# Norms whose feature sums accumulate on TensorE, and a last layer without GpSimd

## The chip, the cores and the metric

The kernel runs on the eight cores of one Trainium2 chip as one program. Each core has its own 256 tokens of one of two batches and computes them to the end without talking to the others. The metric is the device time of the slowest core in microseconds (us). TensorE (PE in the rows) multiplies, VectorE (DVE), ScalarE (ACT) and GpSimd (POOL) work element by element, SyncE (SP) issues the DMAs.

## The reference, cut to what matters

Eight sublayers follow each other on a token of 256 features, four attentions and four feed-forward networks, and each adds its result to the token. The input of each is a norm over the 256 features:

```
def _layernorm(x, axis=-1, eps=1e-05):
    m = jnp.mean(x, axis=axis, keepdims=True)
    v = jnp.var(x, axis=axis, keepdims=True)
    return (x - m) / jnp.sqrt(v + eps)
...
x = x + _L3_ffn_ref(_layernorm(x, axis=-1), L3_ffn_w1, L3_ffn_b1, L3_ffn_w2, L3_ffn_b2)
```

The last network works in fixed point. Its 1024 hidden values are rounded to multiples of 1/256, go through a GELU that is interpolated on a line between points 0.25 apart, and are rounded again; so is its output:

```
h = float2fix(jnp.einsum('bsd,df->bsf', x, w1) + b1, 8)
h = pwlin_gelu_basic(h, 8, 8)
return float2fix(jnp.einsum('bsf,fd->bsd', h, w2) + b2, 8)
```

## The kernel before, in words

Features lie on the 128 partitions in two halves (KD = 2), tokens along the free axis. The first sublayers run over 1024 tokens; the regions b, c and d run over a core's own 256 (TB), each as one block: first the region's engines meet, then every engine goes through its own list of instructions, kept in step by semaphores. Region b holds the second attention and the experts behind it, c the third, d the fourth attention and the last network. Each region has two norms: n6, n8 and n10 stand at its start, n7, n9 and n11 behind the attention's output projection.

**The norm** (`layer_norm`, from line 176) works on chunks of 128 tokens, two of them. A sum over features is a product with `mean_w`, a matrix of 1/256 (lines 239 to 264): since it runs over partitions, it needs either both halves, accumulated in PSUM, or one half that holds their sum already. At width 1024 it accumulates; at 256 VectorE adds the halves first (`halve`, line 274) and adds the squares' halves afterwards (`fold`, line 280), and each sum is one product. In between VectorE subtracts the mean (line 310), ScalarE squares (line 330), takes Ln and Exp of the variance (lines 336 and 341), and VectorE multiplies (line 317). Behind the projection (line 236) VectorE first adds the residual (line 297). At a region's start TensorE multiplies the context's keys between the two sums (line 520) and the context's values behind the second. `hold_clock` (line 172) is a product whose result nobody reads.

**The last network** (`fixed_point_network`, from line 1069) has 1024 hidden features in four units of 256 by 256 tokens, a tile of 128x512 each. TensorE computes all hidden products (line 1099), ScalarE adds the bias (line 1118). VectorE rounds (`to_steps`, line 1138), finds the quarter (`to_quarter`, 1143) and the rest (`to_rest`, 1148). ScalarE takes the GELU at both ends of the quarter (lines 1126 and 1127), GpSimd subtracts the two (line 1133), VectorE multiplies with the rest (1154), adds (1158) and rounds (1163). The unit's products with the second weights follow on TensorE (line 1108), which waits for one unit after the other. VectorE's order is written out: the steps of unit u + 1, the rest of u, the quarter of u + 1, then product, line and rounding of u - 1. At the end each half of the output is biased and rounded (line 1183) and added to the token (line 1186), both halves through the first step before the second, and one DMA writes both (line 1874).

Of the kernel before, what the change touches and what calls it, by code (L numbers as in the profile page):

```python
# [17 lines left out]
ALU = mybir.AluOpType  # L18
# [4 lines left out]
P = 128  # L23
B, S, D = 2, 1024, 256
PARTS = CORES // B
TA = S
TB = S // PARTS
KD = D // P
# [139 lines left out]
def hold_clock(pe, m, count, bank, column=0):  # L168


    for _ in range(count):
        pe.matmul(m.ps[:, bank, column:column + P], m.mean_w[:, :], m.ones[:, 0:P], start=True, stop=True)


def layer_norm(r, m, name, src, dst, width, src_ready, gain=None, shift=None, linear_of=None, plus=None, plus_ready=always, plus_gain=None,
# [9 lines left out]
    CW = chunk_of(width)  # L185
    chunks = range(width // CW)
    per = KD if linear_of or plus_gain else 1
    mean, centred, squared, var, log, rstd, scaled = r.semaphores(
        name, ("mean", "centred", "squared", "var", "log", "rstd", "scaled"))
    if width == TB:  # L190
        halved, folded = r.semaphores(name, ("halved", "folded"))
    if linear_of:
        projected, = r.semaphores(name, ["projected"])
    if plus is not None:
# [8 lines left out]
    sq, rs = m.sq, m.rs  # L203

    def at(c):
        return slice(c * CW, (c + 1) * CW)
# [12 lines left out]
    def there(eng, c):  # L219

        if plus is not None:
            eng.wait_ge(ready, per * (c + 1))
        else:
            src_ready(eng, (c + 1) * CW)

    def tensor(pe):
        if linear_of:
            operand, operand_ready, weight, _ = linear_of
            w = weight.get(pe) if isinstance(weight, Part) else m.weight(pe, *weight)
            for c in chunks:  # L230
                operand_ready(pe, (c + 1) * CW)
                if c >= 2:
                    pe.wait_ge(ready, per * (c - 1))
                for j in range(KD):
                    for k in range(KD):
                        mm = pe.matmul(m.ps[:, 4 + KD * (c % 2) + j, 0:CW], w[:, k, j * P:(j + 1) * P], operand[:, k, at(c)],  # L236
                                       start=k == 0, stop=k == KD - 1)
                mm.then_inc(projected, 1)
            if width == TB:
                hold_clock(pe, m, 3, 3)  # L240

        for c in chunks:
            if width == TA:
                there(pe, c)
                for k in range(KD):
                    mm = pe.matmul(m.ps[:, c, 0:CW], m.mean_w[:, :], src[:, k, at(c)], start=k == 0, stop=k == KD - 1)
                mm.then_inc(mean, 1)
            else:
                pe.wait_ge(halved, c + 1)
                pe.matmul(m.ps[:, c, 0:CW], m.mean_w[:, :], sq[:, c, 0, :], start=True, stop=True).then_inc(mean, 1)  # L250
        if meanwhile:
            meanwhile(pe)
        elif width == TB:
            hold_clock(pe, m, 3, 3)

        for c in chunks:
            if width == TA:
                pe.wait_ge(squared, c + 1)
                for k in range(KD):
                    mm = pe.matmul(m.ps[:, c, 0:CW], m.mean_w[:, :], sq[:, c, k, :], start=k == 0, stop=k == KD - 1)  # L260
                mm.then_inc(var, 1)
            else:
                pe.wait_ge(folded, c + 1)
                pe.matmul(m.ps[:, c, 0:CW], m.mean_w[:, :], sq[:, c, 0, :], start=True, stop=True).then_inc(var, 1)  # L264
        if behind:
            behind(pe)
        elif width == TB:
            hold_clock(pe, m, 4, 3)

    def halve(eng):  # L270

        for c in chunks:
            there(eng, c)
            eng.tensor_tensor(sq[:, c, 0, :], src[:, 0, at(c)], src[:, 1, at(c)], ALU.add).then_inc(halved, 1)

    def fold(eng):

        for c in chunks:
            eng.wait_ge(squared, c + 1)
            eng.tensor_tensor(sq[:, c, 0, :], sq[:, c, 0, :], sq[:, c, 1, :], ALU.add).then_inc(folded, 1)  # L280

    def prepare(dve, c):
        plus_ready(dve, (c + 1) * CW)
# [17 lines left out]
    def vector(dve):  # L301
        if plus is not None and not prepared:
            for c in chunks:
                prepare(dve, c)
        if width == TB:
            halve(dve)
        for c in chunks:
            there(dve, c)
            dve.wait_ge(mean, c + 1)
            dve.tensor_tensor(dst[:, :, at(c)], src[:, :, at(c)], over_features(m.ps[:, c, 0:CW]), ALU.subtract).then_inc(centred, 1)  # L310
        if width == TB:
            fold(dve)

        for c in range(len(chunks) + 2):
            if c < len(chunks):
                dve.wait_ge(rstd, c + 1)
                dve.tensor_tensor(normed[:, :, at(c)], dst[:, :, at(c)], over_features(rs[:, c, :]), ALU.mult).then_inc(scaled, 1)
            if gain and 1 <= c <= len(chunks):
                dve.wait_ge(scaled, c)
                dve.tensor_scalar(normed[:, 1, at(c - 1)], normed[:, 1, at(c - 1)], m.col(gain, 1), m.col(shift, 1), ALU.mult, ALU.add).then_inc(gained_high, 1)  # L320
            if then and c >= 2:
                then(dve, c - 2)
        if again is not None:
            dve.wait_ge(own, 2)
            dve.tensor_tensor(dst[:, :, at(0)], dst[:, :, at(0)], over_features(own_rs[:, :]), ALU.mult).then_inc(own, 1)
# [742 lines left out]
def fixed_point_network(r, m, src, src_ready, dst, b1, b2):  # L1068
# [7 lines left out]
    NU = NF // HB  # L1076
# [13 lines left out]
    def tensor(pe):  # L1090
        m.landed(pe, net)
        src_ready(pe, TB)
        for u in range(NU):
            for f in range(HB):
                F = u * HB + f
                if u >= 2:
                    pe.wait_ge(h_evac, F - 2 * HB + 1)
                for k in range(KD):
                    mm = pe.matmul(m.ps[:, F % (2 * HB), 0:TB], w1[:, k, F * P:(F + 1) * P], src[:, k, 0:TB],  # L1099
                                   start=k == 0, stop=k == KD - 1)  # L1100
                mm.then_inc(h_full, 1)
        hold_clock(pe, m, 6, 7)
        for u in range(NU):
            pe.wait_ge(hidden, u + 1)
            for o in range(KD):
                for f in range(HB):
                    F = u * HB + f
                    mm = pe.matmul(m.ps[:, 4 + o, 0:TB], w2[:, F, o * P:(o + 1) * P], h[:, u, f * TB:(f + 1) * TB],  # L1108
                                   start=F == 0, stop=F == NF - 1)
                if u == NU - 1:  # L1110
                    mm.then_inc(y_full, 1)
# [14 lines left out]
        act.activation(low[:, u], quarter[:, u], ACT.Gelu, bias=m.quarters_off[:, 0:1]).then_inc(g_low, 1)  # L1126
        act.activation(high[:, u], quarter[:, u], ACT.Gelu, bias=m.quarters_off[:, 1:2]).then_inc(g_high, 1)

    def gpsimd(pool):
        for u in range(NU):  # L1130
            pool.wait_ge(g_low, u + 1)
            pool.wait_ge(g_high, u + 1)
            pool.tensor_tensor(high[:, u], high[:, u], low[:, u], ALU.subtract).then_inc(diff, 1)

    def vector(dve):
        def to_steps(u):
            dve.wait_ge(h_evac, (u + 1) * HB)
# [11 lines left out]
                                     op0=ALU.add, op1=ALU.subtract).then_inc(rest, 1)  # L1149

        def to_product(u):
            dve.wait_ge(rest, u + 1)
            dve.wait_ge(diff, u + 1)
            dve.tensor_tensor(high[:, u], value[:, u], high[:, u], ALU.mult).then_inc(prod, 1)  # L1154
# [26 lines left out]
        for o in range(KD):  # L1181
            dve.wait_ge(y_full, o + 1)
            dve.tensor_scalar(yt[:, o, :], m.ps[:, 4 + o, 0:TB], m.col(b2, o), ROUND, ALU.add, ALU.add).then_inc(y_whole, 1)
        for o in range(KD):
            dve.wait_ge(y_whole, o + 1)
            dve.scalar_tensor_tensor(out=dst[:, o, 0:TB], in0=yt[:, o, :], scalar=-ROUND, in1=dst[:, o, 0:TB],
                                     op0=ALU.add, op1=ALU.add).then_inc(y_evac, 1)

    def result(eng, end):
        eng.wait_ge(y_evac, KD)  # L1190

    return Part(result, None, tensor, vector, scalar, gpsimd)


def router(r, m, name, src, src_ready, w, bias, tri, top, gates_d):
# [460 lines left out]
def build(nc, io, out):  # L1656
    class M:
        pass
    m = M()
    with ExitStack() as ctx:  # L1660
# [204 lines left out]
        with region("d", TB) as r:  # L1865
            n10 = layer_norm(r, m, "n10", x, n, TB, always, meanwhile=lambda pe: xd.keys_of_context(pe),
                            behind=lambda pe: xd.values_of_context(pe))
            xd = cross_attention(r, m, "xd", n, n10.ready, t, TB, 16, "keep", 0.25, "d_bq", "d_bk", "d_bv", small, context_first=True)
            n11 = layer_norm(r, m, "n11", x, n, TB, None, linear_of=(t, xd.ready, ("d", "wo"), "d_bo"), plus=x)
            f3 = fixed_point_network(r, m, n, n11.ready, x, "f3_b1", "f3_b2")  # L1870

            def store(sp):
                f3.ready(sp, TB)
                sp.dma_start(out.rearrange("(k p) n -> p k n", p=P), x[:, :, 0:TB]).then_inc(stored, 16)
                sp.wait_ge(stored, 16)
            r.run([n10, xd, n11, gelu_table(), f3, Part(sync=store)])
            r.sem_ctx.close()

# [99 lines left out]
```

## Time and profile before

| | |
|---|---|
| runs | 637.5 and 654.28 us, median 645.89 |
| profiled execution | 631.96 us, span of its slowest core 630.2 |
| spans of the eight cores | 619.8 to 630.2 us |
| PE / DVE / ACT / POOL busy in the span | 93% / 64% / 53% / 27% |
| mean granted clock of TensorE | 0.980 to 0.986 |

Times in the rows are us from the start of a core's span unless marked ns. A row of a timeline gives start, length, engine, line, operation, output and inputs, shape and count; in brackets stands how long the engine was idle before it and what ended the wait. One product of fp32 operands is two records on TensorE. A granted clock of 1.00 is 2.4 GHz, 0.50 is 1.2 GHz. A busy TensorE says little here, as its matmuls overlap; the chain of waits and the timelines say more.

### The profile page before, as it was taken

The numbers are of one execution on the slowest core, as the hardware profiler recorded it, in microseconds if no ns is written. First come the engines' busy times: TensorE is split into PE (matmuls) and PEld (weight loads), VectorE is DVE, ScalarE is ACT, GpSimd is POOL, SyncE is SP. The second block draws the span as 40 slices with busy tenths as digits, with TensorE's granted clock in tenths as the row PEclk, the third lists the DMA queues.
The fourth block names the chain that finished last, engine by engine and source line by source line (L and its number), as shares of the span: only waits on it lengthen the run. The fifth ranks groups of instructions, "written<-read, shape, count | busy, mean of one in ns | idle before, by whom it ended". The sixth has DMA issues, their size and how long they took to land. (4 is left out here: it accounts for less than half of the span.)

```text
span 630.2 us, 11946 instructions; the slowest of 8 cores (619.8 to 630.2 us)
## 1 busy us (share of the span) xinstructions
PE 584.9 (93%) x4616; PEld 476.0 (76%) x4616; DVE 401.4 (64%) x836; ACT 334.4 (53%) x644; POOL 168.6 (27%) x147
## 2 busy tenths in 40 slices
PE   7999899999799999988889999999889999998875
PEld 6877689997455444438667999998678999996664
DVE  1648461767778999921364567676737677677565
ACT  2365455325425777785145756552457666643560
POOL 0200006000200000000001879980007798930020
PEclk9999899999899999999799999999999999999997
DMA  8850000400378000000980396643200984300000
GB/s 246 223 153 3 1 1 2 133 2 1 93 204 276 8 2 1 2 2 1 283 249 19 108 316 217 217 148 135 84 2 11 305 286 147 123 2 2 1 2 17
DMA packets 43822, 63.38 MB, mean 101 GB/s; under 512 B 7699, under 2 KB 36214, under 8 KB 43446
## 3 DMA queue, kind: packets, MB, share of 16 engines
q1 hardware_dynamic: 43766, 62.62, 31.9%
q8 instruction: 37, 0.61, 0.4%
q14 instruction: 19, 0.16, 0.1%
HBM read 58.87 MB, written 5.05 MB: 101 GB/s over the span
## 5 line engine op out<-in xcount | busy, mean ns | idle before, releaser
L942 POOL TENSOR_TENSOR f_w1l<-raw,f_w1h 128x512 fp32r<-128x512 f32 x56 | 70.5, 1292 | 89.9 <-ACT f_w1h L906 89.7
L1626 DVE TENSOR_REDUCE self_mp<-ps 128x1 f32<-128x512 f32 x128 | 81.2, 684 | 5.5 <-PE ps L1434 3.0
L1577 ACT ACTIVATE self_pr<-ps 128x1024 f32<-128x1024 f32 x64 | 65.4, 1025 | 26.1 <-PE ps L1524 26.1
L989 DVE CAST f_hh<-ps 128x256 fp32r<-128x256 f32 x112 | 47.3, 422 | 48.3 <-ACT ps L927 47.3
L948 POOL TENSOR_TENSOR f_w2l<-raw,f_w2h 128x512 fp32r<-128x512 f32 x56 | 72.0, 1317 | 2.9 <-ACT f_w2h L910 2.9
L824 PE MATMUL ps<-f_hh,f_w2h 128*128 128x256 f32 x224 | 63.8, 285 | 2.4 <-DVE f_hl L991 2.4
L824 PE MATMUL ps<-f_xh,f_w1h 128*128 128x256 f32 x224 | 64.4, 288 | 0.1
L927 ACT ACTIVATE ps<-ps,vec_sb 128x256 f32<-128x256 f32 x80 | 35.8, 448 | 54.2 <-PE ps L826 54.1
L825 PE MATMUL ps<-f_hl,f_w2h 128*128 128x256 f32 x224 | 63.4, 283 | 0.0
L826 PE MATMUL ps<-f_hh,f_w2l 128*128 128x256 f32 x224 | 63.4, 283 | 0.0
L825 PE MATMUL ps<-f_xl,f_w1h 128*128 128x256 f32 x224 | 63.4, 283 | 0.0
L826 PE MATMUL ps<-f_xh,f_w1l 128*128 128x256 f32 x224 | 63.4, 283 | 0.0
L991 DVE TENSOR_TENSOR f_hl<-ps,f_hh 128x256 fp32r<-128x256 f32 x112 | 47.5, 424 | 3.8
L824 PEld LDWEIGHTS ps<-f_hh,f_w2h 128*128 128x128 f32 x224 | 43.0, 192 | 3.2 <-DVE f_hl L991 3.2
L824 PEld LDWEIGHTS ps<-f_xh,f_w1h 128*128 128x128 f32 x224 | 43.0, 192 | 0.7 <-DVE f_xl L959 0.5
L825 PEld LDWEIGHTS ps<-f_xl,f_w1h 128*128 128x128 f32 x224 | 43.0, 192 | 0.1
L825 PEld LDWEIGHTS ps<-f_hl,f_w2h 128*128 128x128 f32 x224 | 43.0, 192 | 0.0
L826 PEld LDWEIGHTS ps<-f_hh,f_w2l 128*128 128x128 f32 x224 | 43.0, 192 | 0.0
L826 PEld LDWEIGHTS ps<-f_xh,f_w1l 128*128 128x128 f32 x224 | 43.0, 192 | 0.0
L1510 PE MATMUL ps<-self_pr,self_vg 128*16 128x256 f32 x512 | 39.8, 384 | 1.3 <-ACT self_pr L1577 0.6
L1434 PE MATMUL ps<-self_kk,self_qg 32*128 32x512 f32 x128 | 39.0, 454 | 0.1
L1524 PEld LDWEIGHTS ps<-self_qm,self_kk 32*128 32x128 f32 x256 | 18.9, 183 | 26.3 <-issue 22.1
(351 smaller groups left out, 1281.0 us busy)
## 6 DMA issues: line engine op xcount, KB each, us to landing
raw<-in_f_w SPq DMA_DIRECT2D x38, 1024.0 KB, 9.0
raw<-in_fa_w SPq DMA_DIRECT2D x2, 1024.0 KB, 8.8
self_kk<-self_keys SPq DMA_DIRECT2D x1, 2048.0 KB, 12.1
bias_table<-bias_by_offset SPq DMA_DIRECT2D x2, 616.0 KB, 7.0
x_all<-in_xT SPq DMA_DIRECT2D x2, 512.0 KB, 7.6
square_a_sb<-in_square_a SPq DMA_DIRECT2D x1, 1024.0 KB, 11.4
square_slots<-in_square_s SPq DMA_DIRECT2D x1, 1024.0 KB, 18.1
self_keys<-in_keys_pad SPq DMA_DIRECT2D x1, 1024.0 KB, 13.9
```

Source lines behind the costliest of these rows:

```text
L824: pe.matmul(out, st_h, mv_h, start=first, stop=False)
L825: pe.matmul(out, st_h, mv_l, start=False, stop=False)
L826: return pe.matmul(out, st_l, mv_h, start=False, stop=last)
L927: act.activation(full, full, func, bias=bias).then_inc(h_raw, 1)
L942: pool.tensor_tensor(piece1(w1l[:, s], q), piece1(raw1(e), q), piece1(w1h[:, s], q).bitcast(F32), ALU.subtract).then_inc(w1_split, 1)
L948: pool.tensor_tensor(piece2(w2l[:, s], q), piece2(raw2(e), q), piece2(w2h[:, s], q).bitcast(F32), ALU.subtract).then_inc(w2_split, 1)
L989: dve.tensor_copy(hh[:, f % RING, :], full).then_inc(h_high, 1)
L991: dve.tensor_tensor(hl[:, f % RING, :], full, hh[:, f % RING, :].bitcast(F32), ALU.subtract).then_inc(h_split, 1)
L1434: mm = pe.matmul(to, qg[of_head(j), g, i * P:(i + 1) * P], kk[of_head(j), g, half * BANK:(half + 1) * BANK], start=True, stop=True)
L1510: mm = pe.matmul(m.ps[ROWS * j:ROWS * j + COLS, 4, 0:TB], vg[:, kc, g * HG + j, :], pr[:, step // 2 % 2, kc % 2, j, :], start=kc == 0, sto ...
L1577: act.activation(pr[:, step // 2 % 2, :, heads[0]:heads[0] + 2, :].rearrange("p k h q -> p h k q"), m.ps[:, 2 * (step % 2):2 * (step % 2) ...
L1626: dve.tensor_reduce(mp[:, g % 2, i, j, half:half + 1], source, AX, ALU.max).then_inc(misc_free, 1)
```

## The change

In the norms over 256 tokens `halve` and `fold` are gone with their semaphores. The mean's product waits for the token itself and runs over both halves, accumulating; the variance's waits for the squares and does the same. In the last network VectorE subtracts the two GELUs, ahead of its multiplication, and GpSimd has no part left. TensorE runs `hold_clock` ahead of the wait for unit 1 and unit 2 (six products each) and unit 3 (two). The output's halves go through both of VectorE's last steps one after the other, and each has its own DMA.

```
         for c in chunks:
-            if width == TA:
-                there(pe, c)
-                for k in range(KD):
-                    mm = pe.matmul(m.ps[:, c, 0:CW], m.mean_w[:, :], src[:, k, at(c)], ...)
-                mm.then_inc(mean, 1)
-            else:
-                pe.wait_ge(halved, c + 1)
-                pe.matmul(m.ps[:, c, 0:CW], m.mean_w[:, :], sq[:, c, 0, :], start=True, stop=True).then_inc(mean, 1)
+            there(pe, c)
+            for k in range(KD):
+                mm = pe.matmul(m.ps[:, c, 0:CW], m.mean_w[:, :], src[:, k, at(c)], start=k == 0, stop=k == KD - 1)
+            mm.then_inc(mean, 1)
...
-                pe.wait_ge(folded, c + 1)
-                pe.matmul(m.ps[:, c, 0:CW], m.mean_w[:, :], sq[:, c, 0, :], start=True, stop=True).then_inc(var, 1)
+            pe.wait_ge(squared, c + 1)
+            for k in range(KD):
+                mm = pe.matmul(m.ps[:, c, 0:CW], m.mean_w[:, :], sq[:, c, k, :], start=k == 0, stop=k == KD - 1)
+            mm.then_inc(var, 1)
...
-        if width == TB:
-            halve(dve)
...
-        if width == TB:
-            fold(dve)
...
         for u in range(NU):
+            if u >= 1:
+                hold_clock(pe, m, 6 if u < NU - 1 else 2, 7)
             pe.wait_ge(hidden, u + 1)
...
-    def gpsimd(pool):
-        for u in range(NU):
-            pool.wait_ge(g_low, u + 1)
-            pool.wait_ge(g_high, u + 1)
-            pool.tensor_tensor(high[:, u], high[:, u], low[:, u], ALU.subtract).then_inc(diff, 1)
...
         def to_product(u):
+            dve.wait_ge(g_low, u + 1)
+            dve.wait_ge(g_high, u + 1)
+            dve.tensor_tensor(high[:, u], high[:, u], low[:, u], ALU.subtract).then_inc(diff, 1)
             dve.wait_ge(rest, u + 1)
             dve.wait_ge(diff, u + 1)
...
             dve.wait_ge(y_full, o + 1)
             dve.tensor_scalar(yt[:, o, :], m.ps[:, 4 + o, 0:TB], m.col(b2, o), ROUND, ALU.add, ALU.add).then_inc(y_whole, 1)
-        for o in range(KD):
             dve.wait_ge(y_whole, o + 1)
...
-                f3.ready(sp, TB)
-                sp.dma_start(out.rearrange("(k p) n -> p k n", p=P), x[:, :, 0:TB]).then_inc(stored, 16)
-                sp.wait_ge(stored, 16)
+                for o in range(KD):
+                    f3.half_ready(sp, o)
+                    sp.dma_start(out[o * P:(o + 1) * P, :], x[:, o, 0:TB]).then_inc(stored, 16)
+                sp.wait_ge(stored, 16 * KD)
```

## Rows read from the trace of the kernel before

**Rows 1.** Spans and mean granted TensorE clock of two cores.

```profile
core 3: 630.2 us, clock 0.980
...
core 6: 626.1 us, clock 0.983
```

**Rows 2.** Chain that ended last, core 3: start, length, step.

```profile
608.06 0.94 DVE f_value L1138
...
620.45 5.96 PE ps L1108 x16
```

**Rows 3.** Timeline of core 3, GpSimd and VectorE: start, length, instruction, idle before.

```profile
609.40 1.33 POOL L1133 TENSOR_TENSOR f_high<-f_high,f_low 128x512 f32<-128x512 f32 x1 [0.68 <-ACT f_high L1127]
609.53 1.49 DVE L1143 TENSOR_SCALAR f_quarter<-f_value 128x512 f32<-128x512 f32 x1
610.94 0.68 DVE L1154 TENSOR_TENSOR f_high<-f_value,f_high 128x512 f32<-128x512 f32 x1
...
611.65 0.69 DVE L1158 SCALAR_TENSOR_TENSOR f_low<-f_high,f_low 128x512 f32<-128x512 f32 x1
```

**Rows 4.** VectorE lines 1138, 1143, 1148, core 3: ns min/median/max, first and last start.

```profile
L1138 DVE TENSOR_SCALAR f_value<-f_value x4: 420/428/944, 604.4 to 612.7; 128x512 f32<-128x512 f32 x4
...
L1143 DVE TENSOR_SCALAR f_quarter<-f_value x4: 411/424/1485, 604.8 to 614.7; 128x512 f32<-128x512 f32 x4
...
L1148 DVE SCALAR_TENSOR_TENSOR f_value<-f_quarter,f_value x4: 679/1220/1757, 606.5 to 616.9; 128x512 f32<-128x512 f32 x4
```

**Rows 5.** Windows, cores 3 and 6: busy of PE, PEld, DVE, ACT, POOL; PEclk, DMA.

```profile
618.50:625.00 6.50, 5.71 (x14) 4.01 (x14) 3.54 (x7) 0.00 (x0) 0.00 (x0) 0.50 0.00 0
...
612.00:618.60 6.60, 5.35 (x13) 3.50 (x12) 6.46 (x10) 1.33 (x2) 1.79 (x2) 0.50 0.00 0
```

**Rows 6.** Timeline of core 3, last layer, VectorE, TensorE and the output's issue.

```profile
612.38 0.43 DVE L1163 TENSOR_SCALAR f_h<-f_low 128x512 f32<-128x512 f32 x1
...
612.86 1.99 PE L1108 MATMUL ps<-f_h,raw 128*128 128x256 f32 x8 [2.50 <-DVE f_h L1163]
...
616.51 0.43 DVE L1163 TENSOR_SCALAR f_h<-f_low 128x512 f32<-128x512 f32 x1
...
621.75 0.43 DVE L1163 TENSOR_SCALAR f_h<-f_low 128x512 f32<-128x512 f32 x1
...
626.43 0.48 DVE L1183 TENSOR_SCALAR f_yt<-ps,vec_sb 128x256 f32<-128x256 f32 x1 [0.38 <-PE ps L1108]
...
627.61 0.38 SPq L1874 DMA_DIRECT2D out<-x  x1
```

**Rows 7.** Timeline of core 6, last hidden unit and second output step.

```profile
619.88 0.43 DVE L1163 TENSOR_SCALAR f_h<-f_low 128x512 f32<-128x512 f32 x1
...
622.41 0.48 DVE L1183 TENSOR_SCALAR f_yt<-ps,vec_sb 128x256 f32<-128x256 f32 x1 [0.38 <-PE ps L1108]
```

**Rows 8.** Timeline of core 3, norm n11.

```profile
596.61 0.83 PE L172 MATMUL ps<-ones,mean_w 128*128 128x128 f32 x6
...
597.67 0.71 PE L250 MATMUL ps<-sq_d,mean_w 128*128 128x128 f32 x4 [0.23 <-DVE sq_d L274]
...
598.26 0.75 DVE L310 TENSOR_TENSOR n<-x,ps 128x256 f32<-128x256 f32 x2 [0.45 <-PE ps L250]
...
599.17 0.62 DVE L280 TENSOR_TENSOR sq_d<-sq_d 128x128 f32<-128x128 f32 x2 [0.15 <-ACT sq_d L330]
```

**Rows 9.** Timeline of core 3, norm n10, at the start of region d.

```profile
571.87 0.50 DVE L274 TENSOR_TENSOR sq_d<-x 128x128 f32<-128x128 f32 x2 [0.32 <-PEq L106]
...
572.22 0.71 PE L250 MATMUL ps<-sq_d,mean_w 128*128 128x128 f32 x4 [1.18 <-DVE sq_d L274]
```

**Rows 10.** The halves of region b on core 3, then core 6.

```profile
L274 DVE TENSOR_TENSOR sq_b<-x x4: 283/285/293, 305.1 to 336.5; 128x128 f32<-128x128 f32 x4
...
L274 DVE TENSOR_TENSOR sq_b<-x x4: 278/284/291, 307.6 to 334.4; 128x128 f32<-128x128 f32 x4
```

**Rows 11.** DMA issues: KB, us from issue to landing.

```profile
out<-x SPq DMA_DIRECT2D x1, 256.0 KB, 2.2
```

More of the change, by code:

```diff
@@ L189, in layer_norm @@
         name, ("mean", "centred", "squared", "var", "log", "rstd", "scaled"))
-    if width == TB:
-        halved, folded = r.semaphores(name, ("halved", "folded"))
     if linear_of:
@@ L242, in tensor @@
         for c in chunks:
-            if width == TA:
-                there(pe, c)
-                for k in range(KD):
-                    mm = pe.matmul(m.ps[:, c, 0:CW], m.mean_w[:, :], src[:, k, at(c)], start=k == 0, stop=k == KD - 1)
-                mm.then_inc(mean, 1)
-            else:
-                pe.wait_ge(halved, c + 1)
-                pe.matmul(m.ps[:, c, 0:CW], m.mean_w[:, :], sq[:, c, 0, :], start=True, stop=True).then_inc(mean, 1)
+            there(pe, c)
+            for k in range(KD):
+                mm = pe.matmul(m.ps[:, c, 0:CW], m.mean_w[:, :], src[:, k, at(c)], start=k == 0, stop=k == KD - 1)
+            mm.then_inc(mean, 1)
         if meanwhile:
@@ L256, in tensor @@
         for c in chunks:
[L257 to L262, printed above, removed]
-                pe.wait_ge(folded, c + 1)
-                pe.matmul(m.ps[:, c, 0:CW], m.mean_w[:, :], sq[:, c, 0, :], start=True, stop=True).then_inc(var, 1)
+            pe.wait_ge(squared, c + 1)
+            for k in range(KD):
+                mm = pe.matmul(m.ps[:, c, 0:CW], m.mean_w[:, :], sq[:, c, k, :], start=k == 0, stop=k == KD - 1)
+            mm.then_inc(var, 1)
         if behind:
@@ L268, in tensor @@
             hold_clock(pe, m, 4, 3)
[L270 to L280, printed above, removed]
     def prepare(dve, c):
@@ L310, in vector @@
             dve.tensor_tensor(dst[:, :, at(c)], src[:, :, at(c)], over_features(m.ps[:, c, 0:CW]), ALU.subtract).then_inc(centred, 1)
-        if width == TB:
-            fold(dve)
         for c in range(len(chunks) + 2):
@@ L1187, in vector, with half_ready @@
                                      op0=ALU.add, op1=ALU.add).then_inc(y_evac, 1)
-    def result(eng, end):
-        eng.wait_ge(y_evac, KD)
-    return Part(result, None, tensor, vector, scalar, gpsimd)
+    def half_ready(eng, o):
+        eng.wait_ge(y_evac, o + 1)
+    part = Part(None, None, tensor, vector, scalar)
+    part.half_ready = half_ready
+    return part
 def router(r, m, name, src, src_ready, w, bias, tri, top, gates_d):
```

## The prediction

> **What bounds the kernel now.** I read the spans of all cores first [rows 1]. The slowest core, core 3, takes 630.2 us; the profiled execution reads 631.96, so 1.76 lies around the span. Core 6, the next slowest, needs 626.1: what happens to one core alone counts in the metric. Then the chain of waits of core 3 backwards from its end [rows 2]. In the last layer it is VectorE, step after step, from 608.06, and then 5.96 us of TensorE in one piece. No step of GpSimd is on it, although GpSimd computes there. Why not, the timeline of the two engines tells [rows 3]: while GpSimd's subtraction runs (609.40 to 610.73), a VectorE step that begins beside it, at 609.53, takes 1.49 us. Its own line shows the same step at 0.41 to 0.42 otherwise [rows 4]. So GpSimd's cost stands under VectorE's name, as longer steps. Then the clock [rows 5]: on core 3 the granted clock is 0.50, the 1.2 GHz level, for 6.5 us, just while the last products run; on core 6 the same level falls earlier, on 612 to 618.6. Last come the norms [rows 8, 9].
>
> **The last layer, VectorE.** The four GpSimd subtractions go, and with them what they cost VectorE [rows 4]: one step of line 1138 took 0.944 for 0.428, one of 1143 took 1.485 for 0.424, and two of the four of 1148 took 1.757 for 0.679 (the median of four, 1220 ns, is the mean of a short and a long one). Together 0.52 + 1.06 + 2 x 1.08 = 3.7 us. Added are four subtractions of 128x512 on VectorE. The line that multiplies the same tiles is the same form: 0.68 long, 0.71 from its start to that of the step that waits for it [rows 3]. 4 x 0.71 = 2.8 us. VectorE is the chain from 608.06 on and is never short of work: its inputs from ScalarE come earlier than it needs them, since the table steps of a unit wait only for its quarter step, which stays ahead of the subtraction. So all of the difference counts: the last hidden unit, finished at 621.75 + 0.43 = 622.18 [rows 6], comes 0.9 earlier, at 621.3. Bounds: -3.7 (the four subtractions hidden entirely) and +2.8 (the long steps had another cause and stay).
>
> The same rule gives the earlier units: each is ready earlier by what was stretched ahead of it and later by 0.71 for each subtraction. Unit 0, ready at 612.81 before [rows 6], comes at 612.81 - 1.58 + 0.71 = 611.94; unit 1, ready at 616.94, at 616.94 - 2.66 + 1.42 = 615.7; unit 2 at 618.8, from the 620.45 at which its products begin [rows 2].
>
> Is 0.71 the price of a step? The rows say so, since the next step, which waits for the result, starts 0.03 after the end shown. The Trainium skill, VectorE: DVE Perf Modes, section The DRAIN you can't avoid, puts a flush of about the duration less 266 ns behind every VectorE instruction, before the next may start; an estimate by it is 0.68 + 0.41 = 1.09 for each subtraction, 4.4 for four, and VectorE's part would be a loss of 0.7 instead of a gain of 0.9. The trace doesn't agree, for the 0.71 includes whatever is flushed.
>
> **The last layer, TensorE.** Sixteen records end the chain on core 3; the first eight of a unit at full clock took 1.99 [rows 6]. From the last hidden unit's final step to the second output step is 621.75 to 626.43, 4.68 us, on core 3, and 619.88 to 622.41, 2.53 us, on core 6 with the clock up [rows 6, 7]. So the low clock is 2.15 us of core 3's chain. The change puts 6, 6 and 2 dummy products between the units. Three of them are six records in 0.83 [rows 8], about 0.11 for each further record, so six cost 1.3 to 1.5 us. A unit's eight records at full clock are issued in about 1.74 (0.38 + 0.48 = 0.86 for the four between the two output steps [rows 6]). Unit 0 starts at 611.95 and is issued by 613.7; six dummies end at 615.0, and unit 1 is ready at 615.7. Unit 1 is issued by 617.45, six dummies end at 618.8, and unit 2 is ready at 618.8: it just fits. Two dummies (0.44) end at 621.0 ahead of 621.3. So at the full clock they cost nothing, covered by TensorE's wait for VectorE; at half clock they double and the cover is gone (second rival). Before the level fell on core 3 TensorE had waited 2.50 us for unit 0 [rows 6] and again for each later unit; the dummies fill most of the later waits, so I take the clock as held: then the last products end at 621.3 + 1.99 = 623.3 instead of 626.4.
>
> **The output.** Each half is now rounded and added before the other. The second half's matmuls end 0.86 after the first's, and the first half's two steps take 0.48 + 0.42, so the second waits 0.04. Behind 623.3 come 0.48 + 0.42, and the last DMA is issued near 624.25 instead of 627.61 [rows 6]: -3.4, of which 2.15 is the clock. The write of 256 KB took 2.2 us to land [rows 11]. Of two halves the first is under way when the second is issued. Bounds: -1.1 (half the bytes, half the time) and +0.4 (a second issue of 0.38 that hides nothing); I take -0.4, between them. The Trainium skill, DMA: Bandwidth & Descriptors, section Anatomy of one DMA (of GpSimd's path), gives each transfer a fixed part of some 2.0 us and 436 GB/s beyond it; an estimate by that is -0.3. The row's 2.2 for 256 KB is below the 2.6 that this makes.
>
> **The six norms.** In each, four additions go from VectorE (two halves, two folds) and four products of two records come on TensorE. In the norms behind a projection (three; n11 in [rows 8]) the first mean no longer waits for the half: it starts when the dummies are issued, 596.61 + 6 x 0.11 = 597.27, not 597.67. It has two records more, so VectorE's subtraction starts near 598.08, not 598.26. The variance starts behind ScalarE's square, not behind the fold that begins at 599.17, 0.35 earlier, with 0.22 more for its own records and up to 0.22 for the first chunk's: the two ScalarE steps end 0.2 sooner or alike. I take -0.18 for each. In the norms at a region's start (three; n10 in [rows 9]) the mean starts some 0.35 sooner and is 0.22 longer for the first chunk, 0.44 for the second, and the keys' products behind it are pushed back by as much: 0. Bounds for twelve sums: -0.35 each if the added records hide (-4.2), +0.1 each if none does (+1.2). Together -0.5.
>
> **Sum.** -3.4 - 0.4 - 0.5 = -4.3 against the profiled execution: 627.7. The two runs shown are 637.5 and 654.28, their median 645.89. Both lie above the profiled execution, by 0.9% and 3.5%, so a time of the new kernel will not be read off that execution alone. I take the middle one of the three executions known, 637.5, and subtract the same 4.3: 633. In percent that is 0.7, far below the 2% that a measurement of this kernel can tell from no change.
>
> **Rivals.** *The clock takes the gain or doubles it.* Core 3 needed 31.4 us from the first half of region b's first norm to the last of its second, core 6 only 26.8 [rows 10]: 4.6 us lost to the low level, on one core out of eight. The change moves that region's first products earlier by 0.4 us and adds four records, so the clock may stay up there (core 3 then ends below 624, and the gain is about 6, as core 6 is the slowest with 626.1 less its own 1.3 + 0.4 + 0.5), or another core may fall there (a gain of about 0 to 2, as in an execution where core 3 is no longer alone). For it: the dip is seen on one core only, so it hangs on a small shift. Against a preference for either sign: no row tells which. Times 631 and 636.
>
> *The dummies are in the way: slower than before.* Between units 0 and 1 on TensorE. If the clock is at 1.2 GHz when unit 0 starts, as it nearly is on core 6 [rows 5], unit 0 takes 3.5, six dummies 2.6, and unit 1 starts at 618.0 instead of 615.7; at that level to the end the last products are over at 632, 5.6 behind 626.4, which less 0.4, 0.5 and the 0.2 of the output's order makes +4.5: 642. It decides from the point where the low level lasts beyond unit 1, about 6 us; core 6's lasted 6.6, core 3's 6.5. Since the dummies are themselves work between the units, I hold a level lost to the end for unlikely; a dip of 6 us costs 2.2 against the forecast, and is still a gain of 2: 635.
>
> *A VectorE step costs more than 0.71.* If a pause as long as a short step, 0.43 [rows 4], stood behind each subtraction, four would cost 4.6, VectorE's part would be +0.8 instead of -0.9, and the time 635. It decides from 0.93 a step, where the gain on VectorE is nil. Against it stands the 0.03 between dependent steps [rows 3]. The flush that the Trainium skill names, VectorE: DVE Perf Modes, The DRAIN you can't avoid, would be of this size.
>
> *GpSimd does not cause the long steps.* Then the 3.7 stays and the subtractions add 2.8: 637. Against it: the long step shown begins 0.13 after GpSimd's start and ends 0.29 after its end [rows 3], four steps are long where there are four subtractions, and the same lines are short elsewhere [rows 4].
>
> **How the numbers follow.** Forecast 0.50; the clock in region b otherwise 0.26 (half each way); dummies in the way 0.10; dearer VectorE step 0.07; GpSimd innocent 0.07. On 637.5 all these lie from 631 to 642. The base is the larger unknown: against the profiled execution the forecast is 627.7, and 624 to 625 where the clock stays up everywhere as well; against the median of the two runs it is 641.6, and 646 with the dummies in the way. So the range is 624 to 646, and the time named 633. No case reaches 2% by itself (12.8 us); such a result takes the spread of the runs shown, more easily on the faster side, where the sum lies: faster 0.08, same 0.88, slower 0.04.
>
> **What would show it.** Right: on every core the steps of lines 1138, 1143 and 1148 all take 0.43 to 0.70; GpSimd has no step after the region's memsets; the last hidden unit is ready 0.9 earlier after the layer's first product; TensorE is at the full clock from unit 1 on, and the second output step starts about 2.0 after the last hidden step. In the norms the first square starts up to 0.2 sooner behind a projection. Wrong: a VectorE step above 0.7 with GpSimd idle; records of the last layer at twice their length after unit 1; dummies that end after the hidden unit is ready; an output that lands later than 2.2 after the last issue.

## The result and the profile after

The changed kernel takes 0.9937 of the time before, 95% interval 0.9917 to 0.9958: about 4.0 us less. Its profiled execution reads 624.28 us against 631.96. The medians of all runs, 637.21 (29 runs) and 638.75 (28), are higher, because they also hold executions in which a die ran at a lower clock; ratios and means below leave those out. Over 24 executions of the changed kernel and 34 of the one before (taken beside the experiments' kernels), the mean span of a core fell from 623.14 to 620.05 us, that of the slowest core from 628.0 to 623.9.

Lines 1108, 1113, 1118 and 1124 of the changed kernel on its slowest core, core 7, are the rounding, quarter, rest and difference (count, ns min/median/max, first and last start):

```profile
L1108 DVE TENSOR_SCALAR f_value<-f_value x4: 419/426/427, 599.7 to 607.3; 128x512 f32<-128x512 f32 x4
L1113 DVE TENSOR_SCALAR f_quarter<-f_value x4: 418/420/427, 600.2 to 608.2; 128x512 f32<-128x512 f32 x4
L1118 DVE SCALAR_TENSOR_TENSOR f_value<-f_quarter,f_value x4: 683/684/684, 601.8 to 611.1; 128x512 f32<-128x512 f32 x4
L1124 DVE TENSOR_TENSOR f_high<-f_high,f_low x4: 681/684/686, 604.7 to 614.3; 128x512 f32<-128x512 f32 x4
```

The maxima of [rows 4], 944, 1485 and 1757 ns, are gone. The timeline of the same core around the last layer:

```profile
592.20 0.83 PE L172 MATMUL ps<-ones,mean_w 128*128 128x128 f32 x6
592.87 1.06 PE L243 MATMUL ps<-x,mean_w 128*128 128x128 f32 x8
...
593.59 0.87 DVE L286 TENSOR_TENSOR n<-x,ps 128x256 f32<-128x256 f32 x2 [0.58 <-PE ps L243]
...
597.21 7.14 PE L1073 MATMUL ps<-n,raw 128*128 128x256 f32 x32 [0.65 <-DVE n L291]
...
604.68 0.68 DVE L1124 TENSOR_TENSOR f_high<-f_high,f_low 128x512 f32<-128x512 f32 x1
...
605.46 0.69 DVE L1127 TENSOR_TENSOR f_high<-f_value,f_high 128x512 f32<-128x512 f32 x1
...
616.54 0.43 DVE L1136 TENSOR_SCALAR f_h<-f_low 128x512 f32<-128x512 f32 x1
...
619.05 0.48 DVE L1156 TENSOR_SCALAR f_yt<-ps,vec_sb 128x256 f32<-128x256 f32 x1
...
619.57 0.42 DVE L1158 SCALAR_TENSOR_TENSOR x<-f_yt,x 128x256 f32<-128x256 f32 x1
```

The mean's eight records follow the six dummy records at once, where [rows 8] show a wait. From the start of the difference (604.68) to that of the product that waits for it (605.46) 0.78 us pass. Counted from the layer's first product (597.21), the last hidden unit is there after 19.76 us and VectorE is done after 22.78. In the kernel before, core 6 begins the layer at 600.00, and its last hidden unit [rows 7] is there 20.3 us later:

```profile
600.00 7.14 PE L1099 MATMUL ps<-n,raw 128*128 128x256 f32 x32 [0.65 <-DVE n L317]
```

From the start of region d on (GpSimd's first step there), such fixed points agree within 0.03 us on every core whose clock stays up, so the gain can be split by them. In regions b and c cores at the full clock still differ, by 1.6 us in the changed kernel, since ScalarE can have to wait there for the experts' weights. So it does on core 7, and at the same place not at all on core 6:

```profile
365.81 1.15 ACT L880 ACTIVATE f_w1h<-raw 128x512 fp32r<-128x512 f32 x2 [2.79 <-DMA raw<-in_f_w]
```

For these two regions the fastest cores are compared. Before and after: from the start of region b to that of c 129.38 and 129.09; from c to d 130.49 and 130.34; from d to the last layer's first product 30.05 and 29.76; from there to the last hidden unit 20.30 and 19.76, to VectorE's end 23.54 and 22.78; from there to the end of the span 2.6 and 2.2. The norms give 0.73, the last layer 0.76 (0.54 up to the last hidden unit, 0.22 by the order of the steps behind it), the output 0.4: 1.9 us together. The other part of the 3.1 us by which the mean span fell is put down to the clock; the experiments look at that. Of the eight cores before, all fell to 1.2 GHz in the last layer, of those after, none; core 3 lost 4.6 us at the start of region b [rows 10] and core 1 0.7 in region c.

### The profile page after: what moved, and what is told of

The parts are those of the page before. It is cut to its first block and busy times, and to the rows that moved or that the text cites. A ratio compares the mean times of both kernels' runs of the same rounds, so it can differ in the third digit from the quotient of the medians.

```text
span 621.2 us, 12067 instructions; the slowest of 8 cores (615.5 to 622.2 us)
## 1 busy us (share of the span) xinstructions
PE 583.7 (94%) x4692; PEld 479.5 (77%) x4692; DVE 392.9 (63%) x816; ACT 335.1 (54%) x644; POOL 162.8 (26%) x143
```

## The experiments

**norms_only and last_only**, either half of the change alone:

```
norms_only: before, with layer_norm() of the changed kernel
last_only:  the changed kernel, with layer_norm() of before
```

> Kernel before with the change to the norms alone; last layer as before. Theory (the gain is the sum of the steps, and the norms' part is what the profile of the changed kernel shows between fixed points: 0.03 us in each norm at a region's start, 0.26, 0.14 and 0.26 in those behind a projection): 0.75 us less than before, ratio 0.999, and the last layer keeps its low clock and its long VectorE steps. Rival (the earlier products at a region's start also keep the clock up in region b, and that is the larger part): 2 to 3 us less, ratio 0.995 to 0.997.

> Kernel before with the change to the last layer and the output alone; norms as before. Theory (sum of the steps): from the layer's first product to the last hidden unit 19.76 us instead of 20.30, to the end of the sum 22.78 instead of 23.54 on a core at full clock, the output 0.4 us faster, and no core at the low clock there: 1.2 us less on an undisturbed core, 2 to 3.5 on the slowest, ratio 0.994 to 0.997. Rival (the clock there does not matter to the slowest core): 1.2 us less, ratio 0.998.

Measured: 0.996 (0.9929 to 0.9992) for the norms, 0.9983 (0.9962 to 1.0003) for the last layer. The fixed points are those forecast (29.76 and 20.31; 30.05 and 19.76). Against the kernel before on the same chip the mean span falls by 1.2 us with the norms alone and by 1.35 with the last layer alone, each uncertain by about 0.3. For the norms that is more than their 0.73, though not by much more than the uncertainty; their ratio lies in the rival's range, and its interval reaches the theory's 0.999. With the norms alone seven of the eight cores still fall to the low clock in the last layer. With the last layer alone none does, but two fall at the start of region c, as one did before, and the ratio is the rival's 0.998: the clock in the last layer was worth less to the slowest core than the theory had it.

**start_late** tests whether waiting at a region's start brings such falls. VectorE makes TensorE wait there:

```
+        if at_start:
+            pe.wait_ge(late, 4)          # ahead of the mean's products
...
+        for n in range(4 if at_start else 0):
+            if n:
+                dve.wait_ge(late, n)
+            dve.tensor_tensor(sq[:, n % 2, :, :], src[:, :, at(0)], src[:, :, at(1)], ALU.add).then_inc(late, 1)
```

> Changed kernel in which TensorE's first product in each norm at a region's start waits for four dependent additions of 128x256 on VectorE, about 1.7 us. Theory (TensorE's wait at a region's start decides whether the clock falls there: 1.06 to 1.53 us before, 0.5 to 0.9 now): the low level falls within 15 us behind the start of regions b, c or d on at least half of the eight cores, and costs 0.7 to 4.6 us where it does, beside some 1.7 us of waiting per region. Rival (the falls there on 4 of 16 cores with the old norms were chance): at most one core.

TensorE waited 2.3 to 3.2 us, and seven of eight cores fell, at 14 of 24 region starts. Region c on core 0, TensorE's timeline and two windows (length, busy of PE, PEld, DVE, ACT, POOL, granted clock, DMA share, GB/s):

```profile
440.09 2.07 PE L248 MATMUL ps<-x,mean_w 128*128 128x128 f32 x8 [2.58 <-DVE sq_c L291]
441.96 1.83 PE L503 MATMUL ps<-context_reversed,square_slots 128*128 128x77 f32 x8
...
430.00:438.00 8.00, 7.28 (x60) 6.89 (x58) 6.01 (x16) 2.39 (x4) 0.00 (x0) 1.00 0.24 81
438.00:447.00 9.00, 6.91 (x28) 6.04 (x28) 3.33 (x9) 2.21 (x8) 0.76 (x4) 0.62 0.45 146
```

After a wait of 2.58 us the eight records take 2.07 instead of 1.13. The same products in the changed kernel, at the start of region d on core 7:

```profile
567.50 1.13 PE L243 MATMUL ps<-x,mean_w 128*128 128x128 f32 x8 [0.83 <-PEq L106]
568.46 1.01 PE L494 MATMUL ps<-context,square_slots 128*128 128x77 f32 x8
```

TensorE waits 0.83 there, and waited 1.18 in [rows 9]. In the profiled executions of three kernels with the old norms (before, last_only, holds_before) 8 of 72 region starts fell; in seven with both new sums none of 168. That a wait of 2.3 to 3.2 us brings falls is shown. Whether the shorter wait or the four added records remove them is not told apart, and the length of the wait does not decide alone: with the old norms TensorE waits 1.06 at region c on all 24 cores, of which five fell, and 1.18 at region d, where none did; with both new sums it waited 1.01 to 2.07 at the start of region b on 17 of 56 cores, and none fell. With the mean's new sum alone (mean_only below) 1 of 24 starts fell. Over the 24 cores with the old norms the falls cost 0.75 us a core on average.

**no_holds and holds_before**, the dummy products taken out of the changed kernel, or put into the one before:

```
         for u in range(NU):
-            if u >= 1:                                       # no_holds
-                hold_clock(pe, m, 6 if u < NU - 1 else 2, 7)
+            if u >= 1:                                       # holds_before
+                hold_clock(pe, m, 6 if u < NU - 1 else 2, 7)
             pe.wait_ge(hidden, u + 1)
```

> Changed kernel without the 6, 6 and 2 dummy products in the last layer. Theory (they keep TensorE at the full clock, and that is worth about 2 us to the slowest core): the low level is back in the last layer on most cores, the last hidden unit still comes 19.76 us after the layer's first product, and the second output step comes up to 2.1 us later than 2.08 behind it on cores where the level falls late; ratio to the kernel before 0.995 to 0.998. Rival (the dummies are idle work; VectorE alone made the gain and its shorter waits keep the clock up by themselves): 0.993 to 0.994, as with them.

> Kernel before with the 6, 6 and 2 dummy products alone; GpSimd and the norms as before. Theory (the long waits for VectorE are what lets the clock fall in the last layer, and the dummies don't make up for them, as with the idle GpSimd subtraction): the low level falls in the last layer on most of the eight cores, as before; on cores where it falls while dummies are issued the second output step comes later than 22.38 us behind the layer's first product. Rival (the dummies alone keep the clock up): no core at the low level there, the second output step at 22.4 on all eight.

Without them 0.9945 (0.9922 to 0.9967), indistinguishable from the change, and the second output step 21.84 us behind the first product on all eight cores, as the rival had it. Two cores fell, early, where VectorE's work covers it. Core 1, window and timeline:

```profile
603.00:608.00 5.00, 4.28 (x12) 3.23 (x13) 4.69 (x9) 0.00 (x0) 0.00 (x0) 0.66 0.00 0
...
603.72 5.45 PE L1082 MATMUL ps<-f_h,raw 128*128 128x256 f32 x16 [1.86 <-DVE f_h L1134]
609.48 1.99 PE L1082 MATMUL ps<-f_h,raw 128*128 128x256 f32 x8 [0.32 <-DVE f_h L1134]
```

With the dummies in the kernel before, all eight cores fell, and the dummies were in the way. Core 3, window, TensorE and VectorE:

```profile
606.00:610.00 4.00, 4.00 (x14) 3.35 (x15) 3.93 (x7) 1.33 (x2) 1.60 (x2) 0.57 0.01 2
...
613.77 1.89 PE L1110 MATMUL ps<-f_h,raw 128*128 128x256 f32 x8
615.50 0.61 PE L172 MATMUL ps<-ones,mean_w 128*128 128x128 f32 x4
615.94 1.89 PE L1110 MATMUL ps<-f_h,raw 128*128 128x256 f32 x8
...
614.76 0.43 DVE L1165 TENSOR_SCALAR f_h<-f_low 128x512 f32<-128x512 f32 x1
...
617.88 0.48 DVE L1185 TENSOR_SCALAR f_yt<-ps,vec_sb 128x256 f32<-128x256 f32 x1 [0.38 <-PE ps L1110]
```

The last unit is ready at 615.19 and its products start at 615.94, behind the dummies; the second output step comes 2.69 behind that readiness instead of 2.1. So the dummies do not suffice, and without them the time is the same. VectorE's shorter steps alone took the falls in the last layer from seven of eight cores (norms_only) to two (no_holds); with the dummies as well, there was none on the 56 cores of seven kernels.

**pool_aside**, the cause of VectorE's long steps. GpSimd works at the old moments, on tiles of its own:

```
+        for u in range(NU):
+            pool.wait_ge(g_low, u + 1)
+            pool.wait_ge(g_high, u + 1)
+            pool.tensor_tensor(own[:, 0], own[:, 1], own[:, 2], ALU.subtract).then_inc(own_done, 1)
...
```

> Changed kernel in which GpSimd, at the moment where it subtracted before, subtracts two 128x512 tiles of its own that nobody reads; nothing waits for it. Theory (VectorE's long steps come from GpSimd working at the same time, whatever it works on): VectorE steps that run beside a GpSimd subtraction take 1.0 to 2.0 us instead of 0.43 to 0.69 again, four or more of them, and the last hidden unit comes 2.5 to 4 us later than 19.76 us behind the layer's first product. Rival (they came from the data's way through GpSimd, its waits and its tiles): 19.76 as without it.

On all eight cores the last hidden unit came after 23.26 us, 3.5 later. Core 0:

```profile
602.25 1.33 POOL L1172 TENSOR_TENSOR f_own<-f_own 128x512 f32<-128x512 f32 x1 [0.68 <-ACT f_high L1105]
602.38 1.49 DVE L1115 TENSOR_SCALAR f_quarter<-f_value 128x512 f32<-128x512 f32 x1
...
605.29 0.69 DVE L1133 SCALAR_TENSOR_TENSOR f_low<-f_high,f_low 128x512 f32<-128x512 f32 x1
605.40 1.71 POOL L1172 TENSOR_TENSOR f_own<-f_own 128x512 f32<-128x512 f32 x1 [1.82 <-ACT f_high L1105]
606.02 1.37 DVE L1138 TENSOR_SCALAR f_h<-f_low 128x512 f32<-128x512 f32 x1
```

The same 1.49 as in [rows 3], and now the final rounding is long too: whichever VectorE step begins while GpSimd works pays, with no data between them, and ends 0.28 us behind GpSimd (607.39 behind 607.11). A step that had begun before GpSimd, as at 605.29, keeps its 0.69; there GpSimd's subtraction takes 1.71 instead of 1.33. All eight cores fell to the low clock in the last layer, despite the dummies.

**wait_ahead**, the price of a difference:

```
         def to_product(u):
+            dve.wait_ge(rest, u + 1)
             dve.wait_ge(g_low, u + 1)
...
-            dve.wait_ge(rest, u + 1)
             dve.wait_ge(diff, u + 1)
```

> Changed kernel with one line moved: VectorE waits for the rest ahead of the difference instead of ahead of the product, which then has one wait. Theory (each difference costs 0.79 us to the start of the product, not 0.71 as forecast, because the product has two waits): 0.71, and the last hidden unit 19.44 us after the layer's first product instead of 19.76. Rival (the 0.08 belongs to the subtraction itself): 0.79 and 19.76.

19.48 on all eight cores. On core 3 the difference and the product:

```profile
601.26 0.68 DVE L1125 TENSOR_TENSOR f_high<-f_high,f_low 128x512 f32<-128x512 f32 x1
601.98 0.69 DVE L1127 TENSOR_TENSOR f_high<-f_value,f_high 128x512 f32<-128x512 f32 x1
```

0.72 instead of 0.78: the second wait ahead of the product costs 0.06 to 0.08 each time, although what it waits for is long there.

**one_dma**, the output in one piece:

```
-                for o in range(KD):
-                    f3.half_ready(sp, o)
-                    sp.dma_start(out[o * P:(o + 1) * P, :], x[:, o, 0:TB]).then_inc(stored, 16)
+                f3.half_ready(sp, KD - 1)
+                sp.dma_start(out.rearrange("(k p) n -> p k n", p=P), x[:, :, 0:TB]).then_inc(stored, 16)
...
```

> Changed kernel with the output written by one DMA of 256 KB behind both halves. Theory (the second half's transfer alone lies behind the end, and that is worth 0.4 us): from VectorE's last step to the end of the span 2.5 to 2.6 us instead of 2.1 to 2.3. Rival (the fixed part of a transfer is all that counts): 2.1 to 2.3 as with two.

2.57 to 2.61 from VectorE's end to that of the span, on all eight cores, against 2.15 to 2.34. The change's own row of DMA issues:

```profile
out<-x SPq DMA_DIRECT2D x2, 128.0 KB, 1.7
```

**mean_only**, the fold back on VectorE in the changed kernel:

```
...
+                pe.wait_ge(folded, c + 1)
+                pe.matmul(m.ps[:, c, 0:CW], m.mean_w[:, :], sq[:, c, 0, :], start=True, stop=True).then_inc(var, 1)
...
```

> Changed kernel in which the variance's sum is folded on VectorE again and only the mean's runs accumulating on TensorE. Theory (the mean starts earlier behind the dummies, the variance gains 0.35 and gives most of it back in added records): of the 0.27 us of a norm behind a projection two thirds stay, so from the region's start to the last layer's first product 29.84 to 29.90 us (29.76 changed, 30.05 before). Rival (the fold is what paid): 29.95 to 30.05.

29.85 us from the start of region d to the last layer's first product, against 29.76 and 30.05: in region d the mean's sum brings two thirds of the norms' gain, the variance's the rest.

**interleaved**, twice, the second time beside **after_again**. VectorE is the layer's chain, so its order is what is left to improve. The edit also moves the wait for the rest ahead of the difference, as wait_ahead did, and leaves 5, 5 and 0 dummies:

```
+        for u in range(1, NU - 1):
+            to_difference(u - 1)
+            to_steps(u + 1)
+            to_product(u - 1)
+            to_rest(u)
+            to_line(u - 1)
+            to_quarter(u + 1)
+            to_hidden(u - 1)
...
```

> Changed kernel with VectorE's order in the last layer rewritten: the steps of two units alternate, so that a step that waits for the one before it has another between, and the difference of unit 0 fills the wait for unit 2's steps; the wait for the rest stands ahead of the difference; 5, 5 and 0 dummies. Theory (VectorE sets the layer's end; a dependent step follows after its full length and 0.03, or 0.10 with two waits, an independent one some 0.10 before its end): the last hidden unit about 17.7 us after the layer's first product instead of 19.76, the second output step 19.8 to 20.2 instead of 21.84; about 1.7 us less than the changed kernel, ratio to the kernel before 0.990 to 0.992. Rival (TensorE's products and dummies become the bound behind it, or ScalarE's tables come too late): hidden units earlier, output as before, ratio 0.993 to 0.994.

> The changed kernel as it is, beside the kernel of the next run on the same chip. Both theories: 0.993 to 0.996 of the kernel before.

> The kernel with VectorE's rewritten order again, beside the changed kernel. Theory (the 1.99 us between fixed points in the last layer count in full, on every core): mean span of all cores 2 us below that of the changed kernel, ratio to the kernel before lower by 0.003. Rival (they are lost in what the clock does elsewhere): no difference beyond the intervals.

0.9922 (0.9895 to 0.9948) and 0.9924 (0.9896 to 0.9952); the changed kernel in the same company 0.9956 (0.9931 to 0.9981). The last hidden unit came after 17.77 us, the second output step after 19.85, on all sixteen cores. Core 4, VectorE:

```profile
600.77 0.68 DVE L1125 TENSOR_TENSOR f_high<-f_high,f_low 128x512 f32<-128x512 f32 x1
601.37 0.42 DVE L1108 TENSOR_SCALAR f_value<-f_value 128x512 f32<-128x512 f32 x1
601.71 0.68 DVE L1129 TENSOR_TENSOR f_high<-f_value,f_high 128x512 f32<-128x512 f32 x1
602.31 0.68 DVE L1118 SCALAR_TENSOR_TENSOR f_value<-f_quarter,f_value 128x512 f32<-128x512 f32 x1
```

Independent steps of 0.68 follow each other every 0.60. Of the 1.99 us between the fixed points 0.28 are wait_ahead's, and the rest is the order's and the dummies'. Beside the changed kernel on the same chip the mean span is 618.75 against 620.71: 1.96 lower, uncertain by about 0.3, as forecast. The ratio is lower by 0.003, also as forecast, but there the intervals overlap.

## Why the prediction came out as it did

- **GpSimd's cost under VectorE's name: right.** pool_aside shows it with no data between the engines, and that only steps which begin while GpSimd works are held. The 3.7 us are gone.
- **Four differences at 0.71: mis-sized.** They cost 0.78 to 0.79, by the second wait. VectorE's part is -0.54, not -0.88; wait_ahead gives back 0.28 of it. The order of the last steps gives 0.22 more. The rule of the Trainium skill (VectorE: DVE Perf Modes, The DRAIN you can't avoid) would have made it a loss; the rows 604.68 and 605.46 above hold 0.10 between the end of one step and the start of the next, not 0.41.
- **"I take the clock as held", because of the dummies: right in outcome, for the most part wrong in cause.** The clock is held on all cores, but no_holds takes as long without the dummies, with two cores falling where it costs nothing, and holds_before and pool_aside fall with them. The 2.15 us credited to it were core 3's alone; on the other seven cores before, the fall cost at most 0.17. Over the 16 cores of before and norms_only it is 0.45 on average.
- **The output: right.** -0.4 as taken; the estimate by the Trainium skill (DMA: Bandwidth & Descriptors, Anatomy of one DMA) had been -0.3.
- **The norms: mis-sized.** -0.26, -0.14 and -0.26 behind the projections for -0.18 each, -0.03 at each region's start for 0: -0.73, not -0.5.
- **The clock at the regions' starts: held for a coin toss, and it was not one.** The prediction had the place, its cost on core 3 and the shorter wait, and gave both signs the same chance. start_late shows that waiting there brings falls, and the counts (8 of 72 starts, then none of 168) speak for one sign; how the change ends them stays open. It is worth 0.75 us a core.
- **The sum.** 1.9 + 0.45 + 0.75 = 3.1 for the mean span, as measured, though the agreement is closer than the numbers allow: the measured 3.1 is uncertain by about 0.2, and waits for the experts' weights scatter in both kernels. For the slowest core it is 4.1, which fits falls that had hit single cores hard. The forecast of -4.3 was added up for core 3 of one execution and is near this partly by luck, because terms missed in opposite directions. The time named, 633, has less to stand on: no execution of the changed kernel took between 628.53 and 636.98, so the base of 637.5 was a guess, and the median of 637.21 lies in the range because the range is wide. Of the rivals, GpSimd's innocence fell, and the dearer step was 0.78 to 0.79, short of the 0.93 from which it decides; dummies in the way were seen, in holds_before only.

Open: falls near 15, 75, 162 and 285 us, in code that the change leaves alone, still differ from core to core, and the start of region b, which comes later on cores that spent longer at the low clock ahead of it, is spread over 9 us. Open too is why a wait of the same length brings a fall at a region's start on one core and not on another.

## What to carry to other kernels

An engine that never stands on the chain of waits can still set its length: compare the minimum and the maximum of equal steps on the engine that does, and see what ran beside the long ones. Where the metric is the slowest of many cores, split the trace at fixed points on every core; the steps' own gain and the clock's then come apart, and a term read off one unlucky core is seen to be one. Dummy products are worth testing against their absence, since a shorter wait may do the same.

## What the runs showed of the hardware

- A VectorE step with one input (the quarter, 128x512 in and out) is held by GpSimd's subtraction as a step with two is: 1.49 for 0.42, with unrelated tiles. Held is the step that begins while GpSimd works, and it ends 0.28 behind GpSimd; one that began 0.11 ahead of GpSimd kept its 0.69, and GpSimd's subtraction took 1.71 for 1.33.
- A second wait ahead of a VectorE step costs 0.06 to 0.08 us even when it is satisfied (0.78 from start to start, 0.72 without it).
- After 2.58 us of waiting TensorE's records took 2.07 for 1.13, at the 1.2 GHz level. The length of the wait does not decide alone: at 1.06 five of 24 cores fell at the start of region c, at 1.18 none of 24 at that of region d.
